# Expert layers' attention: queries and keys in separate stacks, fetched by SyncE, with the first split, clears and writes rearranged

## The chip, the cores and the metric

The kernel runs on one core of a Trainium2 chip. The metric is the device time of one execution in microseconds, the median of three runs. Of two kernels the one with the smaller time is the faster.

## What is computed

The model is a chain of eight layers on 1024 tokens of width 128 in x, arranged for the kernel as SEQS = 8 sequences of 512 rows. Two of the layers are expert layers, and each begins with causal attention of 16 heads of width 8 and rotary positions. That attention is the part that the change touches:

```python
def _rotate_half(x):
    x1, x2 = jnp.split(x, 2, axis=-1)
    return jnp.concatenate([-x2, x1], axis=-1)
...
def _attention(x, wq, wk, wv, wo):
    ...
    q = q * cos + _rotate_half(q) * sin
    k = k * cos + _rotate_half(k) * sin
    scores = jnp.einsum('bhqd,bhkd->bhqk', q, k) * scale
    causal = jnp.triu(jnp.ones((S, S), bool), k=1)
    scores = jnp.where(causal, -jnp.inf, scores)
    attn = jax.nn.softmax(scores, axis=-1)
    out = jnp.einsum('bhqk,bhkd->bhqd', attn, v)
    ...
h = x + _attention(_rmsnorm(x, g1), wq, wk, wv, wo)
y = h + _moe(_rmsnorm(h, g2), w_router, wg, wu, wd)
```

Everything else of the model is the same in both kernels.

## The kernel before

The stages run one behind the other: gla, ffn, favor, ffn, taylor, moe, ssd, moe. The function `attention_stage` is the first half of each moe stage and so runs twice. Every engine has its own program, written out by hand in order, and engines wait for each other by semaphores. An instruction that waits holds everything that stands behind it on its engine.

A stage goes through 8 sequences s, each of 8 head pairs t (the code also calls a pair p), each pair of 3 units u. For a unit, TensorE (PE) makes the rows of scores by queries (`query_rows`, L1652), VectorE (DVE) takes their largest value (`row_max`, L1331), TensorE makes the scores by keys (`key_rows`, L1693), ScalarE (ACT) takes the exponential (`weigh`, L1522), GpSimd (POOL) masks the diagonal tiles (L1442), and TensorE adds up the weighted values (`sums`, L1718). `query_rows` runs four pairs ahead: at pair t it is at pair t + 4 of the same sequence, and from t = 4 on at pair t - 4 of the next one.

Both scores read `stack`, which holds the queries and keys as three bf16 parts in 48 partitions for each of two heads e (e = 0 from partition 0, e = 1 from 64), for two sequences b = s % 2. It is filled by a detour through DRAM. These are its steps for a sequence s:

- TensorE projects (`project`, L1634), VectorE multiplies by cos and sin (`turn_products`, L1323; n = 0 are queries, n = 1 keys).
- GpSimd splits each into three bf16 parts in five instructions (`split`, L1423 to L1433). In the loop the ten instructions of sequence s + 2 stand at fixed units (t, u), from (5, 2) of sequence s on; the keys' last one is at (0, 2) of sequence s + 1.
- SyncE (SP) writes the parts to `scratch` in DRAM in 6 DMAs for the queries and 6 for the keys (`write_parts`, L1584).
- ScalarE waits until all 12 have landed and fetches the stack back in 2 DMAs of 768 KB, one for each e (`load_stacks`, L1503 and L1505). This stands at (1, 2) in ScalarE's program, in front of the exponentials of pair 2.
- The first query rows of sequence s + 1 wait for the stack. They stand at (4, 0) on TensorE.

SyncE also sends the rows of largest values into `stack`, four DMAs for each quarter m (`send_max`, L1592); `key_rows` waits for them at t = 0, 2, 4 and 6. Its order in a sequence is quarter 1 of this sequence, both `write_parts` of the next, quarters 2 and 3, quarter 0 of the next sequence.

At the start of a stage GpSimd norms the four row tiles of sequence 0 (L1409), clears `stack` and `vals` (L1400 to L1403), splits queries and keys of sequence 0, norms sequence 1 and splits that. TensorE's first instruction waits for all the clears:

```python
pe.wait_ge(set_up, 4)
...
turn_rows(0)
project(0, 0, 4)
for p in range(4):
    for u in range(UNITS):
        query_rows(0, p, u)
    ...
turn_rows(1)
project(1, 0, 4)
```

VectorE runs the statistics of sequence 0, the products of sequence 0, the statistics of the other seven (L272 to L294), the row maxima of the first four pairs, and the products of sequence 1.

## Time and profile before

| | us |
|---|---|
| median of three runs | 3486.18 |
| lowest and highest | 3483.22, 3491.31 |
| the profiled execution | 3484.32 |
| its span | 3482.5 |
| PE busy over the span | 2637.7 (76%) |
| DVE busy | 2211.2 (63%) |
| ACT busy | 1517.6 (44%) |
| POOL busy | 737.8 (21%) |

The profiled execution lies 1.2 us outside of its span, and 1.9 us below the median. The busy shares are averages over stages with different limits. The first attention stage lies between 1555 and 2030 us of the span, the second between 2722 and 3200. A row of the timeline gives the start, the duration, the engine, the line, the operation with its output and inputs, how many instructions are merged, and in brackets how long the engine sat idle before and what ended that. SPq and ACTq rows are the issuing of DMAs by SyncE and ScalarE, not the transfers.

### The profile page before, as it was taken

How to read it: one execution, taken by the hardware profiler on the slowest of the kernel's cores; microseconds unless marked ns; L12 is line 12 of the kernel's file. 1: busy time of each engine (PE TensorE's matmuls, PEld its weight loads, DVE VectorE, ACT ScalarE, POOL GpSimd, SP SyncE). 2: the span in 40 equal slices, each digit the busy share in tenths (PEclk: the TensorE clock that was granted, in tenths of full speed). 3: DMA queues.
4: the chain of work that ended last, by engine and by line, in shares of the span. 5: the costliest groups of instructions: out<-in, count | busy, mean ns of one | idle time of the engine just before them, and what ended most of it. 6: DMA issues, size and time to landing. Idle time of an engine off the chain costs nothing. (4 is left out here: it accounts for less than half of the span.)

```text
span 3482.5 us, 57709 instructions
## 1 busy us (share of the span) xinstructions
PE 2637.7 (76%) x19328; PEld 1539.0 (44%) x19328; DVE 2211.2 (63%) x6876; ACT 1517.6 (44%) x2337; POOL 737.8 (21%) x1110
## 2 busy tenths in 40 slices
PE   5886977774979999944777769946777277776896
PEld 2333645553634444421222347835666122222785
DVE  4345856667866676645766746667777467665664
ACT  2433533332545555531544546633343045445564
POOL 0000000000000000004555445320000255453643
PEclk9897999997999999975887869967776578887898
DMA  2000000000000000043233103310000142330233
GB/s 96 0 0 0 0 1 0 0 0 1 0 1 1 0 0 0 0 148 73 51 61 74 38 23 101 88 29 0 0 0 0 37 74 51 61 74 2 83 94 86
DMA packets 110657, 117.38 MB, mean 34 GB/s; under 512 B 14352, under 2 KB 102416, under 8 KB 108304
## 3 DMA queue, kind: packets, MB, share of 16 engines
q1 hardware_dynamic: 100240, 73.18, 7.7%
q10 hardware_dynamic: 2048, 25.17, 4.6%
q0 software_dynamic: 8192, 16.79, 1.7%
q8 instruction: 97, 1.59, 0.2%
q14 instruction: 80, 0.66, 0.1%
HBM read 60.82 MB, written 53.74 MB: 33 GB/s over the span
## 5 line engine op out<-in xcount | busy, mean ns | idle before, releaser
L1331 DVE CUSTOM_DVE_ANT_0 bank<-bank,late 128x512 f32<-128x512 f32 (+3 forms) x1024 | 473.4, 521 | 253.5 <-PE bank L1652 251.3
L1522 ACT ACTIVATE attn_weights<-bank 128x1024 f32<-128x1024 f32 (+1 forms) x384 | 338.8, 882 | 328.3 <-PE bank L1693 252.9
L1409 POOL TENSOR_SCALAR attn_xr<-x,attn_outer_mean_var,attn_outer_rstd 128x128 f32<-128x128 f32 x64 | 50.8, 797 | 1542.8 <-DVE attn_outer_rstd L294 1542.8
L1442 POOL TENSOR_SCALAR_AFFINE_SELECT attn_weights<-attn_weights 128x256 f32<-128x256 f32 x512 | 203.2, 410 | 377.4 <-ACT attn_weights L1522 373.2
L1693 PE MATMUL bank<-attn_stack 50*128 50x512 bf16 (+3 forms) x1024 | 154.4, 340 | 139.7 <-ACT attn_weights L1522 139.0
L1718 PE MATMUL bank<-attn_weights,attn_vals 128*32 128x512 f32 (+3 forms) x2048 | 238.8, 572 | 7.0 <-POOL attn_weights L1442 3.9
L1652 PE MATMUL bank<-attn_stack 48*128 48x512 bf16 (+3 forms) x1024 | 156.8, 348 | 109.1 <-DMA attn_stack<-attn_scratch 94.2
L1101 ACT ACTIVATE taylor_weights<-bank,consts 128x1024 f32<-128x1024 f32 (+1 forms) x192 | 176.3, 969 | 111.7 <-PE bank L1161 111.7
L1038 DVE SCALAR_TENSOR_TENSOR taylor_weights<-taylor_weights,early 128x1024 f32<-128x1024 f32 (+1 forms) x192 | 191.7, 1039 | 6.3 <-ACT taylor_weights L1101 2.5
L1051 DVE RECIPROCAL taylor_den<-taylor_den 128x512 f32<-128x512 f32 x32 | 107.3, 3353 | 124.7 <-ACT taylor_den L1107 124.7
L2030 DVE TENSOR_TENSOR moe_prod<-bank,moe_gate 128x384 f32<-128x384 f32 x184 | 102.5, 557 | 128.2 <-ACT moe_gate L2133 125.1
L2095 POOL DMA_INDIRECT moe_picked<-slot_rows_out,moe_slot x128 | 122.6, 958 | 170.8 <-DMA slot_rows_out<-moe_result 131.0
L2223 PE MATMUL bank<-late,moe_prodT 128*128 x1104 | 154.2, 275 | 2.6 <-ACT moe_prodT L2137 2.6
L1652 PEld LDWEIGHTS bank<-attn_stack 48*128 48x128 bf16 x1024 | 45.5, 99 | 239.2 <-DMA attn_stack<-attn_scratch 98.9
L1169 PE MATMUL bank<-taylor_weights,taylor_vals 128*32 128x512 f32 (+3 forms) x2048 | 151.1, 435 | 0.0
L1331 DVE DVE_READ_ACCUMULATOR2_ANT attn_biggest<- 128x1 f32 x1024 | 143.9, 141 | 0.0
L2223 PEld LDWEIGHTS bank<-late,moe_prodT 128*128 128x128 f32 x1104 | 137.9, 191 | 8.5 <-issue 4.5
L2086 POOL DMA_INDIRECT slot_rows_in<-moe_hr,moe_slot x128 | 124.8, 975 | 59.8 <-issue 43.9
L1693 PEld LDWEIGHTS bank<-attn_stack 50*128 50x128 bf16 x1024 | 46.0, 100 | 201.1 <-ACT attn_weights L1522 162.6
L2137 ACT COPY moe_prodT<-bank 128x384 f32<-128x384 f32 x184 | 88.1, 479 | 101.5 <-PE bank L2232 99.2
L2199 PE MATMUL bank<-expert_parts,moe_parts 128*128 x368 | 121.9, 331 | 1.8 <-ACT moe_parts L2127 1.1
L2200 PE MATMUL bank<-expert_parts,moe_parts 128*128 x368 | 121.3, 330 | 0.0
(442 smaller groups left out, 6011.8 us busy)
## 6 DMA issues: line engine op xcount, KB each, us to landing
attn_stack<-attn_scratch ACTq DMA_DIRECT2D x32, 768.0 KB
attn_scratch<-attn_parts SPq DMA_DIRECT2D x64, 192.0 KB
moe_xin<-slot_rows_in SPq DMA_DIRECT2D x184, 64.0 KB
slot_rows_out<-moe_result SPq DMA_DIRECT2D x184, 64.0 KB
attn_scratch<-attn_parts SPq DMA_DIRECT2D x64, 128.0 KB
attn_scratch<-attn_parts SPq DMA_DIRECT2D x64, 64.0 KB
attn_stack<-attn_max_rows SPq DMA_DIRECT2D x256, 2.0 KB
slot_rows_in<-zero SPq DMA_DIRECT2D x2, 1984.0 KB, 20.1
```

What stands on the lines that cost most here:

```text
L1038: nc.vector.scalar_tensor_tensor(part(n, side, b), part(n, side, b), 0.5, causal(b), ALU.add, ALU.mult).then_inc(weight_ready, 1)
L1101: nc.scalar.activation(part(n, side, b), k.psum[:, 2 * side:2 * side + 2, 0:USED[b]], ACT.Square, bias=k.const(4.0 / 32.0 ** 0.5), scale=C ...
L1169: last = mm(bank[32 * g:32 * g + 32, j * P:512], stationary(j, n * GROUP + g), weights[:, n % 2, g, FLAT[b] + c:FLAT[b] + c + 512 - j * P] ...
L1331: last = nc.vector.tensor_tensor_reduce(rows[:, e, c:c + n], rows[:, e, c:c + n], w("attn_future")[:, 512 - n:512], -1.0, 3e38, ALU.add, A ...
L1442: last = nc.gpsimd.affine_select(own, own, [[0, 2], [1, P]], ALU.is_ge, 0.0, base=0, channel_multiplier=-1)
L1522: nc.scalar.activation(weights[:, p % SLOTS, :, FLAT[u]:FLAT[u] + USED[u]], p_score[:, :, 0:USED[u]], ACT.Exp, scale=SCALE).then_inc(weigh ...
L1652: last = mm(rows[:, e, c:c + (i + 1) * P], stack[own, b, p, 0, i * P:(i + 1) * P], stack[own, b, p, 1, 0:(i + 1) * P], start=True, stop=True)
L1693: last = mm(p_score[:, e, c:c + 512 - j * P], stack[own, b, p, 1, j * P:(j + 1) * P], stack[own, b, p, 0, j * P:512], start=True, stop=True)
L1718: last = mm(p_sum[32 * c:32 * c + 32, j * P:512], vals[:, j * HEADS + h, (1 - e_of_rows) * VW:(3 - e_of_rows) * VW], weights[:, (2 * m + c ...
L2086: nc.gpsimd.indirect_dma_start(out=rows_in[part][:, :], out_offset=at, in_=hr[:, row, :], in_offset=None).then_inc(sent[part], 16)
L2095: nc.gpsimd.indirect_dma_start(out=picked[:, n, row % PLACES, :], out_offset=None, in_=rows_out[part][:, :], in_offset=at).then_inc(fetche ...
L2223: ins = mm(p_down[:, 0:P], prodT[:, i % 2, m * P:(m + 1) * P], w("moe_wd")[:, bass.ds(owners[i] + m * P, P)], start=(m == 0), stop=(m == H ...
```

## The change

The stack's axes are turned: `stack[:, b, n, pair, :]` holds queries (n = 0) and keys (n = 1) apart, and `scratch` likewise, so that each can be written and fetched alone. SyncE issues all fetches; ScalarE's `load_stacks` is gone. A fetch is 2 DMAs for queries and 2 for keys, each of half the size, with half as long a run in each partition. In the loop SyncE fetches the queries of the next sequence behind `send_max(s, 1)`, writes its keys, and fetches these; the queries of the sequence after that are written at the end of the sequence. GpSimd's split steps are put in another order, all five of the queries first ((5, 2) to (7, 0)), then the keys ((7, 1) to (0, 2)).

At the start VectorE does the clears and the split of sequence 0's keys, ScalarE writes those keys, TensorE waits only for the first of the four clears' signals (the identity), the stack of sequence 0 comes in two pieces (the first two pairs, then six), and the projection of sequence 1 stands in front of the first query rows.

```diff
@@ sizes and signals
-    STACK_DMAS, PART_DMAS = 2, 6
+    STACK_DMAS, PART_DMAS, FIRST_PAIRS = 4, 6, 2
-        stack = sb("stack", [P, 2, PAIRS, 2, 512], BF16)
+        stack = sb("stack", [P, 2, 2, PAIRS, 512], BF16)
-        scratch = nc.dram_tensor(f"attn{n_stage}_scratch", (2, 2, 6, 64, 2, 512), BF16, kind="Internal").ap()
+        scratch = nc.dram_tensor(f"attn{n_stage}_scratch", (2, 2, 2, 6, 64, 512), BF16, kind="Internal").ap()
@@ vector
+                def clear():
+                    for n in range(2):
+                        nc.vector.memset(stack[:, n, 1, :, :].bitcast(F32), BOTH_ONES).then_inc(set_up, 1)
+                    nc.vector.memset(vals[:, :, :], 0.0).then_inc(vals_cleared, 1)
+                    dve.wait_ge(vals_cleared, 1)
+                    nc.vector.memset(vals[:, :, VW + D:VW + D + 1], 1.0).then_inc(set_up, 1)
+
+                def split_first_keys():
+                    dve.wait_ge(qk_read, 4)
+                    rest, own = qk[:, 1, :], parts[:, 1, :, :]
+                    step = Steps(dve, first_split, 0, 4)
+                    step(nc.vector.tensor_tensor(rest, rest, turned[:, 1, :], ALU.add))
+                    step(nc.vector.tensor_copy(own[:, 0, :], rest))
+                    step(nc.vector.tensor_tensor(rest, rest, own[:, 0, :], ALU.subtract))
+                    step(nc.vector.tensor_copy(own[:, 1, :], rest))
+                    nc.vector.tensor_tensor(own[:, 2, :], rest, own[:, 1, :], ALU.subtract).then_inc(part_ready[1], 1)
+                    step.end()
+
+                clear()
                 turn_products(0, 0, 0, 2)
                 turn_products(0, 1, 0, 2)
+                split_first_keys()
                 outer.statistics(dve, 1)
+                turn_products(1, 0, 0, 2)
+                turn_products(1, 1, 0, 2)
                 for p in range(4):
...
-                turn_products(1, 0, 0, 2)
-                turn_products(1, 1, 0, 2)
@@ gpsimd
-                    if s == 0:
-                        clear()
-                    for n in range(2):
+                    for n in range(s + 1):
                         split(s, n, 0, 5)
@@ scalar
+                def write_first_keys():
+                    act.wait_ge(part_ready[1], 1)
...
                 take_turned(0)
+                write_first_keys()
                 outer.first_guesses(act, 1)
+                take_turned(1)
+                take_max(0, 0)
                 act.wait_ge(set_up, 4)
-                load_stacks(0)
-                take_max(0, 0)
-                take_turned(1)
...
-                            if at == (1, 2) and front(s + 1):
-                                load_stacks(s + 1)
@@ sync
+                def load_stack(s, n, first, last, landed):
+                    sp.wait_ge(written[n], (s + 1) * PART_DMAS * 16)
+                    if s < 2:
+                        sp.wait_ge(set_up, 3)
+                    else:
+                        sp.wait_ge(score_done, unit(s - 2, PAIRS - 1, UNITS - 1))
+                    for e in range(2):
+                        sp.dma_start(stack[64 * e:64 * e + ROWS, s % 2, n, first:last, :].rearrange("p n c -> p (n c)"),
+                                     scratch[s % 2, n, e].rearrange("j (d n) c -> (j d) n c", n=PAIRS)[:, first:last, :].rearrange("p n c -> p (n c)")).then_inc(landed, 16)
+
+                write_parts(0, 0)
                 for n in range(2):
-                    write_parts(0, n)
+                    load_stack(0, n, 0, FIRST_PAIRS, first_pairs)
+                for n in range(2):
+                    load_stack(0, n, FIRST_PAIRS, PAIRS, stack_ready[0])
+                write_parts(1, 0)
                 send_max(0, 0)
                 for s in range(SEQS):
                     send_max(s, 1)
                     if front(s + 1):
-                        for n in range(2):
-                            write_parts(s + 1, n)
+                        load_stack(s + 1, 0, 0, PAIRS, stack_ready[(s + 1) % 2])
+                        write_parts(s + 1, 1)
+                        load_stack(s + 1, 1, 0, PAIRS, stack_ready[(s + 1) % 2])
                     for m in range(2, QUADS):
                         send_max(s, m)
                     if s + 1 < SEQS:
                         send_max(s + 1, 0)
+                    if front(s + 2):
+                        write_parts(s + 2, 0)
@@ tensor
-                pe.wait_ge(set_up, 4)
+                pe.wait_ge(set_up, 1)
...
                 turn_rows(0)
                 project(0, 0, 4)
+                turn_rows(1)
+                project(1, 0, 4)
                 for p in range(4):
...
-                turn_rows(1)
-                project(1, 0, 4)
```

SyncE's DMAs in the loop, before, around one sequence. The first row is quarters 2 and 3, quarter 0 of the next sequence and its quarter 1; then come the writes of queries and keys (12, of which the first three stand here), then the next quarters:

```order
L1592 DMA attn_stack<-attn_max_rows 2x512 x16
L1584 DMA attn_scratch<-attn_parts 64x3x512
L1584 DMA attn_scratch<-attn_parts 64x2x512
L1584 DMA attn_scratch<-attn_parts 64x512
...
L1592 DMA attn_stack<-attn_max_rows 2x512 x16
```

The same place now. The first row is quarters 2 and 3 and quarter 0 of the next sequence; then the queries' writes (6, three shown), quarter 1, the queries' fetch, the keys' writes (6, three shown), the keys' fetch, and the next quarters:

```order
L1604 DMA attn_stack<-attn_max_rows 2x512 x12
L1596 DMA attn_scratch<-attn_parts 64x3x512
L1596 DMA attn_scratch<-attn_parts 64x2x512
L1596 DMA attn_scratch<-attn_parts 64x512
...
L1604 DMA attn_stack<-attn_max_rows 2x512 x4
L1613 DMA attn_stack<-attn_scratch 48x4096 x2
L1596 DMA attn_scratch<-attn_parts 64x3x512
L1596 DMA attn_scratch<-attn_parts 64x2x512
L1596 DMA attn_scratch<-attn_parts 64x512
...
L1613 DMA attn_stack<-attn_scratch 48x4096 x2
L1604 DMA attn_stack<-attn_max_rows 2x512 x12
```

The queries' writes moved ahead of quarter 1, and two fetches stand in SyncE's queue, one on each side of the keys' writes, both in front of quarter 2.

VectorE at the start of a stage, before. L294 ends the statistics of sequence 0; of the four products two stand here, and L272 begins the statistics of the other seven sequences:

```order
L181 TENSOR_TENSOR attn_outer_rstd<-attn_outer_tmp,attn_outer_guess 128x4
L294 TENSOR_TENSOR attn_outer_rstd<-attn_outer_rstd 128x4
L1323 TENSOR_TENSOR attn_qk<-bank,late 128x512
L1323 TENSOR_TENSOR attn_turned<-bank,late 128x512
...
L272 BN_STATS attn_outer_stats<-x 128x6 x28
```

The same place now:

```order
L294 TENSOR_TENSOR attn_outer_rstd<-attn_outer_rstd 128x4
L1364 MEMSET attn_stack 128x2048 x2
L1365 MEMSET attn_vals 128x3072
L1367 MEMSET attn_vals 128x64
L1324 TENSOR_TENSOR attn_qk<-bank,late 128x512
...
L1373 TENSOR_TENSOR attn_qk<-attn_qk,attn_turned 128x512
L1374 CAST attn_parts<-attn_qk 128x512
L1375 TENSOR_TENSOR attn_qk<-attn_qk,attn_parts 128x512
L1376 CAST attn_parts<-attn_qk 128x512
L1377 TENSOR_TENSOR attn_parts<-attn_qk,attn_parts 128x512
L272 BN_STATS attn_outer_stats<-x 128x6 x28
```

The clears stand in front of the first products, and the keys' split between the products and the statistics of the other seven sequences.

## Rows read from the trace of the kernel before

**Rows 1.** Source view of L1522: what ended ScalarE's idle time (us, times)

```profile
  DMA attn_scratch<-attn_parts: 74.9, 14
```

**Rows 2.** Timeline, start of the first expert layer (columns as told above)

```profile
1560.81 3.14 POOL L1409 TENSOR_SCALAR attn_xr<-x,attn_outer_mean_var,attn_outer_rstd 128x128 f32<-128x128 f32 x4 [1100.40 <-DVE attn_outer_rstd L294]
1563.90 3.54 POOL L1400 MEMSET attn_stack<- 128x2048 f32 x2
1570.59 1.08 PE L239 MATMUL bank<-resident,attn_xr 128*128 128x128 f32 x4 [49.03 <-POOL attn_vals L1403]
1574.73 0.69 DVE L1323 TENSOR_TENSOR attn_qk<-bank,late 128x512 f32<-128x512 f32 x1 [14.03 <-PE bank L1634]
1579.56 5.50 DVE L272 BATCH_NORM_STATS2 attn_outer_stats<-x 128x6 f32<-128x128 f32 x28
1581.08 1.15 POOL L1433 TENSOR_TENSOR attn_parts<-attn_qk,attn_parts 128x512 bf16<-128x512 f32 x1
1582.26 8.89 SPq L1584 DMA_DIRECT2D attn_scratch<-attn_parts  x12
1591.19 3.13 POOL L1409 TENSOR_SCALAR attn_xr<-x,attn_outer_mean_var,attn_outer_rstd 128x128 f32<-128x128 f32 x4 [3.92 <-DVE attn_outer_rstd L294]
1593.06 0.83 ACTq L1505 DMA_DIRECT2D attn_stack<-attn_scratch  x2
1606.00 1.03 PE L1652 MATMUL bank<-attn_stack 48*128 48x512 bf16 x6 [27.09 <-DMA attn_stack<-attn_scratch]
1619.87 1.11 PE L239 MATMUL bank<-resident,attn_xr 128*128 128x128 f32 x4
1628.13 1.02 ACT L1522 ACTIVATE attn_weights<-bank 128x1024 f32<-128x1024 f32 x1 [6.33 <-PE bank L1693]
```

**Rows 3.** DMA queues over 1582 to 1594, then 1594 to 1607 us: packets, MB, share

```profile
q1 hardware_dynamic: 1728, 1.57, 57.7%
q10 hardware_dynamic: 128, 1.57, 75.4%
```

**Rows 4.** Timeline of sequence 1 of the first expert layer

```profile
1679.40 1.02 ACT L1522 ACTIVATE attn_weights<-bank 128x1024 f32<-128x1024 f32 x1 [0.63 <-PE bank L1693]
1681.14 2.02 SPq L1592 DMA_DIRECT2D attn_stack<-attn_max_rows  x4
1683.28 8.96 SPq L1584 DMA_DIRECT2D attn_scratch<-attn_parts  x12
1684.39 1.16 POOL L1433 TENSOR_TENSOR attn_parts<-attn_qk,attn_parts 128x512 bf16<-128x512 f32 x1
1694.13 0.78 ACTq L1505 DMA_DIRECT2D attn_stack<-attn_scratch  x2
1695.02 1.02 ACT L1522 ACTIVATE attn_weights<-bank 128x1024 f32<-128x1024 f32 x1 [6.31 <-DMA attn_scratch<-attn_parts]
1696.52 2.14 SPq L1592 DMA_DIRECT2D attn_stack<-attn_max_rows  x4
1707.13 0.39 PE L1652 MATMUL bank<-attn_stack 48*128 48x512 bf16 x2 [2.54 <-DMA attn_stack<-attn_scratch]
1707.57 0.10 PEld L1693 LDWEIGHTS bank<-attn_stack 50*128 50x128 bf16 x2 [0.35 <-DMA attn_stack<-attn_max_rows]
1708.24 1.02 ACT L1522 ACTIVATE attn_weights<-bank 128x1024 f32<-128x1024 f32 x1 [3.01 <-PE bank L1693]
```

**Rows 5.** Timeline of sequence 7, ScalarE: exponentials of pairs 0 and 4

```profile
1982.04 1.03 ACT L1522 ACTIVATE attn_weights<-bank 128x1024 f32<-128x1024 f32 x1 [0.85 <-PE bank L1693]
2004.34 1.02 ACT L1522 ACTIVATE attn_weights<-bank 128x1024 f32<-128x1024 f32 x1 [0.63 <-PE bank L1693]
```

**Rows 6.** Timeline: one VectorE cast beside GpSimd, and the same cast later

```profile
1635.44 1.16 POOL L1433 TENSOR_TENSOR attn_parts<-attn_qk,attn_parts 128x512 bf16<-128x512 f32 x1
1635.57 1.05 DVE L1342 CAST attn_big_parts<-attn_biggest 128x16 bf16<-128x16 f32 x1
1688.90 0.16 DVE L1342 CAST attn_big_parts<-attn_biggest 128x16 bf16<-128x16 f32 x1
```

69 lines of the change are left out of this document (33 added, 36 removed).

## The prediction

> **What bounds the kernel now.** I read first what ended ScalarE's idle time in the attention stages, then the timeline of one start and of one sequence, then what the DMA queues moved.
>
> The exponentials were held 14 times, 74.9 us in all, not by scores but by a transfer into scratch [rows 1]: that is `load_stacks`, which stands in ScalarE's order and waits for SyncE's writes, 5.4 us each, seven times in each of the two layers. Sequence 1 of the first layer shows what it does [rows 4]. Call the first exponential of a sequence T, here 1679.40. The keys' last split step ends at 1685.55 (T+6.2). The twelve writes are issued from 1683.28 and have landed at 1694.13, where ScalarE issues the fetch and goes on, 6.31 us late. The fetch takes until 1707.13, where TensorE, 2.54 us idle, gets its first query rows of the next sequence, and pair 4's exponential starts at 1708.24, T+28.8. So the fetch costs twice, on ScalarE and then on TensorE, and the chain split, write, fetch sets T+28.8. What the engines alone need for the same stretch is seen in sequence 7, which fetches nothing: 1982.04 to 2004.34, 22.3 us [rows 5].
>
> At a stage's start TensorE stands still until GpSimd's clears are over at 1570.59, and then 27.09 us until the stack has landed at 1606.00; the first exponential is at 1628.13 [rows 2].
>
> The sum goes against the profiled execution, 3484.3 us, 1.9 below the median of the runs shown.
>
> **The start, step by step** [rows 2].
> - Clears off GpSimd: the four normed rows are done at 1563.9, so the transposes start at 1564.0 and not at 1570.6, 6.6 earlier, and what TensorE paces up to the last product with it: 1573.0, not 1579.6.
> - The clears on VectorE are 7232 elements a partition. No memset of that size runs on VectorE here. GpSimd took 6.6 us for them; at VectorE's 0.69 us for 512 elements they would be 9.7. I take 8, nearer to a plain stream without a second input. They run from 1560.8 to 1568.8, beside the transposes and the first projection, which ends at 1568.1 (1574.73 less 6.6). The 0.7 us left over (nothing to 2.4) is made up while TensorE paces the products, so I cost them at nothing, 1 us at the worst.
> - The keys' split on VectorE: three two-input operations of 0.69 and two casts, between 0.16 [rows 6] and 0.69, at 0.4: 2.9 us. GpSimd splits the queries at the same time, and there the trace warns: a VectorE cast that takes 0.16 us took 1.05 beside a GpSimd split step, and ended when that did (1636.62 against 1636.60) [rows 6]. Up to three of GpSimd's steps are still to come then, so I add 2.5 (none to 3.2). The statistics start at 1578.5 instead of 1579.56.
> - Those statistics and the four normed rows behind them, 1579.56 to 1594.3, come 1 us earlier: 1593.3. Now sequence 1's projection stands here and takes what the first one did, 8.4 us (1570.59 to the last product's start): query rows can begin at 1601.7.
> - The stack is no longer late: queries split by about 1577, keys by 1578.5. Even all twelve writes at 10.8 us from 1577 (1582.26 to 1593.06) and a whole fetch behind them at 12.9 end at 1600.7. Were that cover gone, the two-piece fetch would still hold only pairs 2 to 7, which come 7 us later.
> - Query rows take 13.9 us as before (1606.00 to 1619.87), to 1615.6. Then the projection used to cover the sending of the largest values; now key rows meet it bare. No row shows how soon it lands after issue; between nothing and 4 us, I take 2. First exponential 1617.8 instead of 1628.1: 10.3 us gained, with ends 7 and 13.
>
> A rule of the Trainium skill reaches further than the row on the cast. SBUF — State Buffer, section "SBUF: two separate sides", says that VectorE and GpSimd share a port pair as an exclusive lock, taken by VectorE's two-port modes and also by its two-input operations when GpSimd reads. By it the adds collide as well as the casts; without it the start would gain 12.8, not 10.3.
>
> **The loop, step by step** [rows 3, 4].
> - ScalarE's wait goes entirely. It is no gain in itself: the chain to the next stack is late next.
> - SyncE, around T: the queries' last split step is now at (7, 0), which by three exponentials a pair lies about T-1. Six writes are half of 8.96 us to issue, until T+3.5; they land 6.4 after the first issue (10.85 for twelve, less the half of the issuing), T+5.4. Quarter 1's largest values take 2.0 us to issue, behind the writes: T+5.5. Its reader is two pairs off. So the queries' fetch leaves at T+5.5.
> - A fetch: 13.0 us for 1.57 MB, of which the 16 engines' work is 75.4% of a 13 us stretch, 9.8. Half the bytes are 4.9, and with the other 3.2 as before 8.1. The queries' data are done at about T+11.4.
> - The keys' writes are issued from T+6.3 to T+10.8. Do they go beside that fetch or behind it? The nearest row: largest values issued from 1696.52, on the other queue, kept TensorE waiting until 1707.57, just behind the fetch that had been issued before them. I take behind: twelve writes are 57.7% of 12 us, 6.9, so six are 3.5: T+14.9, and landed at T+15.8. Beside it would be T+12.5.
> - The keys' fetch, 8.1: T+23.9. The exponential of pair 4 comes 1.1 later (1708.24 less 1707.13): T+25.0 against T+28.8, 3.8 us for each of sequences 1 to 6.
> - Sequence 0 has no queries' write left ahead of quarter 1 there, and so fetches at about T+3.6: 5.3.
> - Queued behind SyncE's wait for the keys' writes is quarter 2's sending; it now leaves at T+16.6 (before T+17.1) and lands behind the fetch, as before.
> - Pairs 4 to 7 and pair 0 stay as they are. GpSimd's steps at pair 0 are three as before, at pair 7 a little longer by one add for two casts; its masks there have room.
>
> Sum: start 2 x 10.3 = 20.6, sequence 0 2 x 5.3 = 10.6, sequences 1 to 6 12 x 3.8 = 45.6; 76.8 us. 3484.3 - 76.8 = 3407.5, and with the 1.9 up to the median I forecast **3409**. With 2.5 to 5.3 a sequence and 7 to 13 a start its own range is 3386 to 3437. The times below are on the median's scale too.
>
> **Rivals.**
> - *The stack is never late.* If the keys' writes run beside the queries' fetch, they land at T+12.5, the stack at T+20.6, and pair 4 could start at T+21.7: the engines' 22.3 then decide. 14 x 6.5 + 20.6 = 112: 3374. For it: writes and fetches go opposite ways, and were never seen together. Against: the largest values above.
> - *The loop gives nothing.* The queries' write comes late (GpSimd lags at pair 7), or all transfers on one queue stretch each other by the 3.8 us; ScalarE's stall is then TensorE's. Only the start is left: 3466. For it: TensorE's wait for the stack is a plain continuation of the chain; against: 13 us of fetch must no longer start after all twelve writes.
> - *Slower.* The fetch's time goes with the number of its runs and not with their length: 48 partitions of half the length take 13 us again, twice in a row. The queries' data are done at T+17.5, the keys' writes land at T+21.9, the stack at T+34.9: 7.2 us lost in each of 14 sequences, 20.6 won: 3566. It decides from 10.8 us a fetch on (3.8 and a fourteenth of 20.6 over two fetches). Against it: the writes moved the same 1.57 MB in 1728 packets with 6.9 us of the engines' time, the fetch in 128 packets with 9.8 [rows 3]; the count of packets isn't what costs.
> - *It doesn't do what it says.* ScalarE or TensorE stays held at the old places: within 0.2%, 3486.
>
> On the third, the Trainium skill has a rule (SBUF — State Buffer, "Door 1: The DMA port swizzle"): partitions 0 to 63 reach only eight of sixteen ports, some 196 GB/s measured there. By it these fetches are port-bound and half the bytes take half the time; the 1.57 MB in 9.8 us here are 160 GB/s, which agrees.
>
> **How the numbers follow.** Forecast 0.58, stack never late 0.20, loop gives nothing 0.14, slower 0.05, nothing changed 0.03. The range reaches up into the third case and down through most of the second: 3370 to 3450. A measurement of this kernel tells 0.2%, 7 us, from no change. Faster 0.92, same 0.03, slower 0.05.
>
> **What the profile after would show.** ScalarE's idle time ended by scratch writes gone; first query rows about 4 us earlier and first exponential about 10; TensorE still idle before the first query rows of the next sequence, some 2 to 3 us, ended by the fetch, with pair 4 at T+25. If that wait is gone and pair 4 at T+22, the writes ran beside the fetch. VectorE's five split operations should take longer than 0.69 where GpSimd's steps lie. I am wrong if a half fetch takes well over 8 us, or if the query rows of the start still wait for the stack.

## The result, and the profile after

The changed kernel takes 3356.91 us (median of 4 runs, 3353.23 to 3357.60), the kernel before took 3484.70 beside it: a ratio of 0.9634, 95% interval 0.9608 to 0.966. That is 128 us less. The forecast was 3409 in a range of 3370 to 3450: the direction was right, the gain was 128 instead of the 77 forecast, and the time lies below the range. The profiled execution of after has a span of 3351.4 us (3482.5 before).

What ends ScalarE's idle time before the exponentials, and TensorE's before the query rows, in the source views of L1534 and L1683 of the changed kernel (releaser: us, times):

```profile
  PE bank L1724: 220.3, 304
  DMA attn_stack<-attn_scratch: 9.2, 13
```

The 74.9 us of [rows 1] are gone from the first view, and TensorE hardly waits for the stack now: 9.2 us, where the same view of before has 193.2 in 32. The view counts a wait twice, once at the weight load and once at the product, and the 193.2 have the two starts in them. Counted at the products alone and without the starts, before has 14 waits of 2.9 us on average, after has 6 of 3.9 us together. The forecast had said that 2 to 3 us of such a wait would be left in each sequence.

Timeline of the start in the changed kernel (start, duration, engine, line, operation, in brackets the idle time before and its end):

```profile
1561.00 1.76 DVE L1364 MEMSET attn_stack<- 128x2048 f32 x1 [0.49 <-DVE attn_outer_rstd L294]
1563.89 1.09 PE L239 MATMUL bank<-resident,attn_xr 128*128 128x128 f32 x4 [42.71 <-POOL attn_xr L1423]
1565.49 2.62 DVE L1365 MEMSET attn_vals<- 128x3072 f32 x1 [0.59 <-issue]
1572.74 1.42 DVE L1373 TENSOR_TENSOR attn_qk<-attn_qk,attn_turned 128x512 f32<-128x512 f32 x1
1574.95 1.52 DVE L1375 TENSOR_TENSOR attn_qk<-attn_qk,attn_parts 128x512 f32<-128x512 f32 x1
1577.57 1.64 DVE L272 BATCH_NORM_STATS2 attn_outer_stats<-x 128x6 f32<-128x128 f32 x8
1592.35 1.11 PE L239 MATMUL bank<-resident,attn_xr 128*128 128x128 f32 x4 [20.37 <-POOL attn_xr L1423]
1599.95 0.61 PE L1683 MATMUL bank<-attn_stack 48*128 48x512 bf16 x6
1616.97 1.02 ACT L1534 ACTIVATE attn_weights<-bank 128x1024 f32<-128x1024 f32 x1 [4.78 <-PE bank L1724]
```

Transposes at 1563.89, statistics at 1577.57, first query rows at 1599.95 without a wait for the stack, first exponential at 1616.97: each within 1.8 us of the forecast, and 11.2 us before the one in [rows 2].

Timeline of sequence 1 of the first expert layer (T = 1658.53), which answers to [rows 4]:

```profile
1657.09 3.91 SPq L1596 DMA_DIRECT2D attn_scratch<-attn_parts  x6
1658.53 1.02 ACT L1534 ACTIVATE attn_weights<-bank 128x1024 f32<-128x1024 f32 x1 [0.63 <-PE bank L1724]
1663.28 0.81 SPq L1613 DMA_DIRECT2D attn_stack<-attn_scratch  x2
1663.59 1.16 POOL L1447 TENSOR_TENSOR attn_parts<-attn_qk,attn_parts 128x512 bf16<-128x512 f32 x1
1664.77 3.92 SPq L1596 DMA_DIRECT2D attn_scratch<-attn_parts  x6
1671.84 0.77 SPq L1613 DMA_DIRECT2D attn_stack<-attn_scratch  x2
1678.47 0.39 PE L1683 MATMUL bank<-attn_stack 48*128 48x512 bf16 x2
1679.82 1.02 ACT L1534 ACTIVATE attn_weights<-bank 128x1024 f32<-128x1024 f32 x1 [0.63 <-PE bank L1724]
```

The keys' writes are issued 1.5 us behind the query fetch and have landed at 1671.84 (T+13.3), where SyncE fetches the keys. The next sequence's first query rows start at T+19.9 without waiting, and pair 4 at T+21.3.

The same sequence in three stretches, T to pair 4, pair 4, pairs 5 to 7: first before, then after (columns: from:to, length, busy time and count of PE, PEld, DVE, ACT, POOL, granted clock, DMA share, GB/s):

```profile
1679.40:1708.24 28.84, 19.47 (x164) 7.89 (x160) 17.86 (x75) 13.15 (x17) 16.04 (x28) 0.75 0.60 111
1708.24:1715.50 7.26, 7.26 (x59) 2.58 (x56) 3.54 (x17) 4.39 (x7) 2.37 (x5) 0.81 0.01 3
1715.50:1730.30 14.80, 11.43 (x98) 3.95 (x101) 14.41 (x58) 8.47 (x11) 9.72 (x18) 1.00 0.01 3
```

```profile
1658.50:1679.80 21.30, 17.90 (x164) 7.46 (x163) 17.23 (x71) 13.27 (x17) 15.42 (x29) 0.84 0.68 149
1679.80:1685.65 5.85, 5.85 (x59) 2.21 (x54) 4.41 (x20) 4.34 (x6) 3.00 (x6) 1.00 0.02 4
1685.65:1700.50 14.85, 11.48 (x98) 3.98 (x102) 14.50 (x57) 8.50 (x11) 9.66 (x17) 1.00 0.02 4
```

The first stretch lost 7.5 us, pairs 5 to 7 nothing. Pair 4 lost 1.4: TensorE runs the same 59 products without a gap in both, at a granted clock of 0.81 before and 1.00 after.

Over the first layer, by the starts of ScalarE's exponentials (means over sequences 1 to 6):

| | forecast | measured |
|---|---|---|
| start to first exponential | 10.3 | 11.2 |
| sequence 0 | 5.3 | 9.7 (51.3 to 41.6) |
| T to pair 4, each of sequences 1 to 6 | 3.8 | 6.1 (28.48 to 22.34) |
| pair 4, each | 0 | 1.6 (7.24 to 5.65) |
| the layer, up to sequence 7 | 38.4 | 66.6 |

The span shrank by 131.1 us, so the second layer and what follows it hold the other 64.5.

### The profile page after: what moved, and what is told of

It is laid out like the page before. It is cut to its first block and busy times, and to the rows that moved or that the text cites. A ratio compares the mean times of both kernels' runs of the same rounds, so it can differ in the third digit from the quotient of the medians.

```text
span 3351.4 us, 57769 instructions
## 1 busy us (share of the span) xinstructions
PE 2601.3 (78%) x19328; PEld 1533.1 (46%) x19328; DVE 2237.7 (67%) x6894; ACT 1517.8 (45%) x2337; POOL 714.0 (21%) x1092
## 5 line engine op out<-in xcount | busy, mean ns | idle before, releaser
L1534 ACT ACTIVATE attn_weights<-bank 128x1024 f32<-128x1024 f32 (+1 forms) x384 | 338.5, 882 | 221.0 <-PE bank L1724 220.3
L1749 PE MATMUL bank<-attn_weights,attn_vals 128*32 128x512 f32 (+3 forms) x2048 | 218.2, 528 | 3.1 <-DVE attn_turned L1324 3.1
L1683 PE MATMUL bank<-attn_stack 48*128 48x512 bf16 (+3 forms) x1024 | 149.2, 332 | 24.8 <-DVE attn_biggest L1332 19.8
L2230 PE MATMUL bank<-expert_parts,moe_parts 128*128 x368 | 122.2, 332 | 1.9 <-ACT moe_parts L2158 1.2
L2231 PE MATMUL bank<-expert_parts,moe_parts 128*128 x368 | 121.6, 331 | 0.0
L2232 PE MATMUL bank<-expert_parts,moe_parts 128*128 x368 | 121.3, 330 | 0.0
```

The source lines that it names most:

```text
L1534: nc.scalar.activation(weights[:, p % SLOTS, :, FLAT[u]:FLAT[u] + USED[u]], p_score[:, :, 0:USED[u]], ACT.Exp, scale=SCALE).then_inc(weigh ...
L1749: last = mm(p_sum[32 * c:32 * c + 32, j * P:512], vals[:, j * HEADS + h, (1 - e_of_rows) * VW:(3 - e_of_rows) * VW], weights[:, (2 * m + c ...
L2230: mm(bank[:, 0:HIDDEN], parts[:, i % 4, 0, :], k.expert_parts[:, 0, bass.ds(at, HIDDEN)], start=True, stop=False)
L2231: mm(bank[:, 0:HIDDEN], parts[:, i % 4, 0, :], k.expert_parts[:, 1, bass.ds(at, HIDDEN)], start=False, stop=False)
L2232: return mm(bank[:, 0:HIDDEN], parts[:, i % 4, 1, :], k.expert_parts[:, 0, bass.ds(at, HIDDEN)], start=False, stop=True)
```

## The experiments

Two theories were set against each other. **Arrival**: the stack comes earlier than forecast, and with TensorE no longer idle pair 4 keeps its clock; the expectations give as its reason that the keys' writes run beside the fetch, which is looked at by itself below. **Stall**: what was gained beyond the forecast is ScalarE's stand at the fetch, and the stack's arrival hardly counts. All edits are to the changed kernel; its 3356.91 us are what they are compared with. The table has the median, the ratio to the kernel before with its interval, the means over sequences 1 to 6 of the first layer, and the waits on the fetch in the whole run as the source view of the query rows adds them up (each counted twice, as said above; in the first row and with the old start the two starts are among them).

| kernel | us | ratio | T to pair 4 | pair 4 | wait on fetch: us, times |
|---|---|---|---|---|---|
| before | 3484.70 | | 28.48 | 7.24 | 193.2, 32 |
| after | 3356.91 | 0.9634 (0.9608 to 0.966) | 22.34 | 5.65 | 9.2, 13 |
| writes behind fetch | 3422.09 | 0.9827 (0.9798 to 0.9856) | 25.42 | 7.11 | 122.8, 28 |
| the same, 12 products | 3420.08 | 0.9796 (0.9773 to 0.9819) | 25.96 | 7.22 | 90.2, 28 |
| the same, 30 products | 3405.18 | 0.9773 (0.9736 to 0.9809) | 25.71 | 5.65 | 27.3, 18 |
| one fetch | 3401.55 | 0.9767 (0.9738 to 0.9796) | 25.07 | 7.38 | 73.0, 27 |
| late writes | 3422.61 | 0.9827 (0.9798 to 0.9857) | 26.03 | 7.21 | 113.8, 28 |
| ScalarE fetches | 3440.72 | 0.9874 (0.9845 to 0.9903) | 29.73 | 5.60 | 2.4, 3 |
| old start | 3385.02 | 0.9691 (0.9665 to 0.9716) | 22.01 | 5.85 | 143.7, 18 |
| TensorE's order | 3358.80 | 0.9618 (0.9595 to 0.9641) | 21.93 | 6.86 | 21.4, 17 |
| early keys | 3359.23 | 0.9642 (0.9607 to 0.9677) | 23.26 | 5.65 | none |
| early keys and order | 3360.02 | 0.9640 (0.9605 to 0.9675) | 23.11 | 6.17 | none |
| spare products | 3348.13 | 0.9618 (0.9586 to 0.965) | 21.63 | 7.17 | 74.7, 28 |
| early keys, spare products | 3325.29 | 0.9551 (0.9524 to 0.9579) | 20.60 | 5.90 | 26.7, 22 |

### The writes behind the fetch

```diff
                         load_stack(s + 1, 0, 0, PAIRS, stack_ready[(s + 1) % 2])
+                        sp.wait_ge(stack_ready[(s + 1) % 2], (s + 1) // 2 * STACK_DMAS * 16 + 32)
                         write_parts(s + 1, 1)
```

> Edit of the changed kernel: after it has issued the fetch of the next sequence's query half, SyncE waits until that has landed before it issues the keys' six writes; all else stays. This puts in place what the prediction assumed (writes behind the fetch). Theory A, stack arrival: the extra gain over the forecast came because the writes run beside the fetch, so that the keys' half is there before TensorE wants it. Then the distance from a sequence's first exponential to that of pair 4 goes from 21.3 us to 22.5-25, pair 4 itself goes back from 5.8 us to about 7.2 (TensorE idles before it and its granted clock drops), TensorE's waits on the fetch go from 9.2 us to over 35 us in all, and the whole comes to 3385-3425 us. Rival B, stall: the extra gain came from ScalarE no longer standing at the fetch in the middle of pair 1, and when the stack arrives hardly counts. Then under 15 us more: 3357-3372.

3422.09 us: 65 more. Sequence 1 of this kernel (T = 1664.71), timeline, and the windows view of its pair 4:

```profile
1669.75 0.81 SPq L1613 DMA_DIRECT2D attn_stack<-attn_scratch  x2
1676.38 3.92 SPq L1596 DMA_DIRECT2D attn_scratch<-attn_parts  x6
1682.12 0.77 SPq L1613 DMA_DIRECT2D attn_stack<-attn_scratch  x2
1688.75 0.61 PE L1684 MATMUL bank<-attn_stack 48*128 48x512 bf16 x2 [2.27 <-DMA attn_stack<-attn_scratch]
...
1689.88:1697.61 7.73, 7.73 (x59) 2.59 (x56) 3.71 (x17) 4.37 (x7) 2.36 (x5) 0.74 0.01 3
```

Here every piece stands alone: a half fetch takes 6.6 us (1669.75 to 1676.38, and from 1682.12 to 1688.75), six writes 5.7. From the query fetch's issue to the keys' fetch it is 12.4 us, in the changed kernel 8.6 (1663.28 to 1671.84). That looks as if reads and writes ran beside each other, but their packets did not. The DMA view of the changed kernel, first from the query fetch's issue to 1668.20, then from there to the keys' fetch (packets that start there, their bytes, and how many are small):

```profile
DMA packets 120, 0.79 MB, mean 161 GB/s; under 512 B 20, under 2 KB 24, under 8 KB 24
DMA packets 881, 0.80 MB, mean 218 GB/s; under 512 B 112, under 2 KB 880, under 8 KB 880
```

A half fetch is 96 packets of 8 KB, six writes are 768 packets of 1 KB. All 96 of the fetch start in the first 4.9 us, and none of the writes' (the other 24 are 4-byte packets and the largest values); the writes' all start in the 3.6 us behind. In all 14 such places of the run the first packet of the writes comes 4.1 to 5.1 us behind the fetch's issue, whether they were issued 0.9 or 3.0 us behind it. So the writes went behind the fetch, as the forecast took it, but for the fetch's last packets, which are still on their way when the writes begin. What ran beside the fetch is the writes' issuing: mostly queued by then, their packets take 3.1 us, where in this kernel they start 1.3 us after the issue and take 4.1.

That this kernel has the stack at T+24.0, forecast T+23.9, is two errors that cancel: its edit waits for the fetch to land, so that the writes have landed at T+17.4 and not at T+15.8, and a half fetch takes 6.6 us and not 8.1. Its total agrees with its parts: 14 sequences x (3.1 up to pair 4 + 1.5 in pair 4) = 64. So arrival holds in that the stack's time decides, though not in its reason; stall, as a theory of the whole, is out.

### TensorE kept at work while it waits

The kernel above, with 12 and then 30 products ahead of the wait for the stack, into the bank that the rows overwrite:

```diff
+                    if s > 0 and p == 0 and u == 0:
+                        for _ in range(6):
+                            for e in range(2):
+                                own = slice(64 * e, 64 * e + ROWS)
+                                mm(p_rows[n % 2][:, e, :], stack[own, 1 - b, 0, PAIRS - 1, 0:P], stack[own, 1 - b, 1, PAIRS - 1, :], start=True, stop=True)
```

> Edit of the kernel with the writes behind the fetch (3422 us): TensorE runs 12 products of 512 columns into the bank of the next rows, overwritten by them, just ahead of its wait for the next sequence's stack; nothing else changes. The rows arrive as late as there. Theory A, clock: pair 4 takes 7.2-8.2 us instead of 5.83 where TensorE stood idle for the stack, since its clock is then granted at half; kept at work it stays near 5.83 while the start of pair 4 stays at T+24-26: 1.5-2 us a sequence less, 3395-3410 us. Rival: pair 4 is long because the late rows put VectorE behind, whatever the clock: 3418-3435 us, pair 4 still over 7 us.

3420.08 us, and pair 4 still takes 7.22. That looks like the rival, but the rows show that the trial was too small. Sequence 1, TensorE, and its pair 4:

```profile
1686.27 1.46 PE L1680 MATMUL bank<-attn_stack 48*128 48x512 bf16 x12
1689.18 0.39 PE L1689 MATMUL bank<-attn_stack 48*128 48x512 bf16 x2 [1.45 <-DMA attn_stack<-attn_scratch]
...
1690.02:1697.41 7.39, 7.39 (x59) 2.55 (x52) 3.79 (x17) 4.36 (x7) 2.36 (x5) 0.77 0.01 3
```

The 12 products took 1.46 us and left 1.45 of idle time, and the clock still fell. So it was repeated with `range(15)`:

> The kernel with the writes behind the fetch, with 30 instead of 12 products ahead of TensorE's wait for the stack: with 12 these ended 1.4 us before the stack came, the granted clock fell to 0.5 two microseconds later, and pair 4 still took 7.4 us (3420 us). With 30 (about 3.6 us) TensorE works until the rows are there. Theory A, clock: pair 4 at 5.8-6.2 us, and, where the products end after the stack has come, 0.5-1 us later; 3395-3415 us. Rival: pair 4 is long for the late rows themselves: over 7 us still, 3418-3440 us.

3405.18 us, 17 less than without products (the two intervals overlap a little, so the rows have to decide). TensorE's row of the products, the rows behind them, and pair 4:

```profile
1689.30 3.40 PE L1680 MATMUL bank<-attn_stack 48*128 48x512 bf16 x30
1692.54 0.38 PE L1689 MATMUL bank<-attn_stack 48*128 48x512 bf16 x2
...
1693.42:1699.25 5.83, 5.83 (x59) 2.21 (x52) 3.74 (x17) 4.34 (x7) 2.36 (x5) 1.00 0.00 1
```

The rows come as late as before (T+25.7), yet pair 4 takes 5.83 us in each of sequences 0 to 5 of the first layer. In sequences 1 to 3 of the second the products ended too early, TensorE still waited 1.9 to 3.3 us, and there pair 4 takes 6.8 to 8.1. Its length is the granted clock's, and the clock falls for TensorE's idle time ahead of it. So a late stack costs twice: the wait, and 1.5 us on average in the pair behind it.

### Where the fetch stands

One fetch for both halves behind the keys' writes; the same with the query writes in the chain as well; and the fetch back on ScalarE:

```diff
-                        load_stack(s + 1, 0, 0, PAIRS, stack_ready[(s + 1) % 2])
                         write_parts(s + 1, 1)
+                        load_stack(s + 1, 0, 0, PAIRS, stack_ready[(s + 1) % 2])
                         load_stack(s + 1, 1, 0, PAIRS, stack_ready[(s + 1) % 2])
```

> Edit of the changed kernel: SyncE writes the next sequence's key parts first and fetches queries and keys together behind them; the query writes still go out a sequence early. Theory A: keys written about 7 us after their issue at T+4.75, both halves fetched in about 8 us from T+12, there at about T+20, which is about where the engines arrive by themselves: 3350-3372 us, T to pair 4 at 21-22 us. Rival C: the early fetch of the query half is itself what the loop lives on; then the stack comes 3 us or more later than in the changed kernel, pair 4 starts at T+24 or later: 3395-3430. Rival B (stall) expects no difference: 3350-3364.

3401.55 us, 45 more: theory A's 3350 to 3372 failed, and the early fetch of the queries counts. GpSimd finishes the keys behind its masks, so their writes left at T+8.9 in sequence 2 (1716.16), and the stack came at T+24.6:

```profile
1716.16 3.93 SPq L1596 DMA_DIRECT2D attn_scratch<-attn_parts  x6
1731.93 0.61 PE L1683 MATMUL bank<-attn_stack 48*128 48x512 bf16 x2 [2.78 <-DMA attn_stack<-attn_scratch]
```

```diff
+                        write_parts(s + 1, 0)
                         write_parts(s + 1, 1)
...
-                    if front(s + 2):
-                        write_parts(s + 2, 0)
```

> Edit of the changed kernel: in the loop SyncE writes both halves of the next sequence after this sequence's second max-row transfer, and then fetches both, so that the twelve writes and the whole fetch stand in one chain again, while ScalarE still fetches nothing. Theory A: the twelve writes take about 14 us from T+4.75 as they did before the change, the fetch about 8: stack at T+27, pair 4 at T+27-28, pair 4 itself 7.2 us: +14 x (6 + 1.4) = about +100: 3430-3475 us. Rival B (stall): ScalarE's stand at the fetch made most of the old sequence length, and it stays gone here: 3357-3405.

3422.61 us, below what arrival gave (3430 to 3475) and above the stall's 3405. SyncE fetches the queries 8.3 us after the first issue in sequence 3 (1766.73 to 1775.07), since it waits for their own six writes alone, and the keys at 1776.81, 10.1 after it; [rows 4] have nothing fetched before 10.9. T to pair 4 is 26.0.

```diff
-                        load_stack(s + 1, 0, 0, PAIRS, stack_ready[(s + 1) % 2])
                         write_parts(s + 1, 1)
-                        load_stack(s + 1, 1, 0, PAIRS, stack_ready[(s + 1) % 2])
...
+                            if at == (1, 2) and front(s + 1):
+                                for n in range(2):
+                                    load_stack(s + 1, n)
```

> Edit of the changed kernel: ScalarE fetches both halves after its third exponential of pair 1, as before the change, waiting there for the scratch writes; SyncE writes only (queries a sequence early, keys after the second max rows). Theory A: keys written by T+12, so ScalarE stands there about 2 us, the fetch of about 8 us ends near T+20, in time; the stand of 2 us delays pair 2 by 1-2 us, part of which the engines make good by pair 4: 3357-3390 us. Rival B (stall): ScalarE's stand costs most of what the loop gained beyond the forecast, 4 us a sequence or more: 3410 us or more.

3440.72 us: the rival's side, 84 more. The source view of the exponentials, and in sequence 2 the keys' writes, ScalarE's two fetches (queries, then keys) and the exponential behind them:

```profile
  DMA attn_scratch<-attn_parts: 99.9, 12
...
1716.14 3.93 SPq L1607 DMA_DIRECT2D attn_scratch<-attn_parts  x6
1718.62 0.91 ACTq L1554 DMA_DIRECT2D attn_stack<-attn_scratch  x2
1726.29 0.78 ACTq L1554 DMA_DIRECT2D attn_stack<-attn_scratch  x2
1727.18 1.02 ACT L1534 ACTIVATE attn_weights<-bank 128x1024 f32<-128x1024 f32 x1 [8.02 <-DMA attn_scratch<-attn_parts]
```

ScalarE stands for 8 us in pair 1, where theory A had 2, and here the stack is there before it is wanted (2.4 us of waits in the whole run), so nothing hides the stand: T to pair 4 is 29.7, pair 4 5.6. Part of the stand is the kernel's own doing. ScalarE's fetch of the queries stands on another queue than SyncE's writes of the keys, and the two do share the time; the DMA view from 1718.62 to 1726.29 (queue, packets, MB, share) has both:

```profile
q10 hardware_dynamic: 128, 0.79, 46.0%
q1 hardware_dynamic: 623, 0.56, 38.5%
```

The six writes take 10.1 us to land (1716.14 to 1726.29), where they take 5.7 alone. So this run puts more on the stand than the 5.4 us that ScalarE stood before the change.

A stall and a late transfer in one chain hide each other in part. An estimate: the old loop with the new start would be at about 3457 us (3484.70 less the 28 that the next section finds for the start). Against that taking away the stall alone (late writes) gives about 34 us, taking away the lateness alone (ScalarE fetches, with the longer stand) about 16, and the change, which took both, 100.

### The start alone, and the collision in it

The start put back, the loop kept (cut to its core; SyncE, ScalarE and TensorE's first lines go back with it):

```diff
-                clear()
                 turn_products(0, 0, 0, 2)
                 turn_products(0, 1, 0, 2)
-                split_first_keys()
                 outer.statistics(dve, 1)
-                turn_products(1, 0, 0, 2)
-                turn_products(1, 1, 0, 2)
...
+                    if s == 0:
+                        clear()
+                    for n in range(2):
+                        split(s, n, 0, 5)
...
-                turn_rows(1)
-                project(1, 0, 4)
                 for p in range(4):
...
+                turn_rows(1)
+                project(1, 0, 4)
```

> Edit of the changed kernel: the start is put back as it was before the change (clears on GpSimd ahead of the transposes, both halves of sequence 0 split on GpSimd, written and fetched as one by SyncE, sequence 1 projected behind the first query rows), the loop stays as changed. The prediction's terms: the start gives 10.3 us a layer, so this should be 20.6 us slower than the changed kernel plus what sequence 0 loses: 3376-3384 us. Reading of the two traces: first exponential 11.2 us a layer later, the first sequence a little longer (the queries of sequence 1 are written within sequence 0): 3379-3400 us. Rival: start and loop hang together (sequence 1's projection in the middle of sequence 0 makes sequence 1's stack late again): over 3400.

3385.02 us, 28 more by the medians (20 by the ratios to the kernel before): the first exponential of the first layer is at 1627.21, 10.2 us later, and the first sequence takes 48.9 us instead of 41.6. So of the 128 us the start holds some 28, counting what it gives sequence 0, and the loop alone about 100; the forecast had 31 for start and sequence 0, and 46 for the rest. The two splits are not quite the same: with the old start sequence 0 still keeps 2.4 us of its gain (51.3 to 48.9).

```diff
                     dve.wait_ge(qk_read, 4)
+                    dve.wait_ge(part_ready[0], 1)
                     rest, own = qk[:, 1, :], parts[:, 1, :, :]
```

> Edit of the changed kernel: VectorE begins the split of the first keys only when GpSimd has split the first queries, so that the two don't run at once. The prediction put 2.5 us on their collision. If the overlap is what stretches VectorE's two longest steps (1.42 and 1.52 us), these come down to about 0.7 each; the split starts 2-3 us later, and the first exponential comes 0-2 us later than 1616.97. Rival: these steps are that long by themselves, the first exponential then comes about 3 us later.

Timeline, VectorE, the two steps that took 1.42 and 1.52 us in the changed kernel:

```profile
1575.36 0.69 DVE L1374 TENSOR_TENSOR attn_qk<-attn_qk,attn_turned 128x512 f32<-128x512 f32 x1 [2.88 <-POOL attn_parts L1448]
1576.54 0.69 DVE L1376 TENSOR_TENSOR attn_qk<-attn_qk,attn_parts 128x512 f32<-128x512 f32 x1
```

Alone they take 0.69 each. The collision is 1.6 us of these two steps and 1.9 of the whole split, which ends 4.8 us after its start in the changed kernel and 3.0 here (the forecast added 2.5); waiting it out moves the first exponential to 1617.95, 1.0 later. The one time taken was 3366.71 us, too few runs to say more. The rule of the Trainium skill that the prediction cited (SBUF — State Buffer, "SBUF: two separate sides"), by which VectorE's two-input operations collide with GpSimd's reads too, agrees with these rows.

### What is left of a sequence

The forecast took the 22.3 us of [rows 5] for what the engines need. Five kernels ask whether that is so.

```diff
+                            if (t, u) == (1, 1) and s > 0:
+                                turn_sums(s - 1, 1)
+                            if (t, u) == (3, 1) and s > 0:
+                                output(s - 1)
+                            if (t, u) == (7, 1):
+                                sums(s, 2, (3, 2))
                             key_rows(s, t, u)
```

> Edit of the changed kernel: TensorE's order alone. Three pieces of work that stand behind the second key rows of pairs 1, 3 and in pair 6 (the transpose of the sums, the output product, the last sums of quad 2) go ahead of the second key rows of pairs 1, 3 and 7, where TensorE waits 1.4, 1.0 and about 1 us for ScalarE. If TensorE is what bounds the loop now (35 us busy of 42), the gaps are filled and 1-2.4 us a sequence fall away, more where the granted clock no longer falls in pair 2: 3310-3345 us. Rival: ScalarE's and VectorE's chain bounds these pairs, and the moved work delays the key rows: 3352-3375 us.

3358.80 us, no gain: the rival's number, but not its reason. In sequences 1 and 4 pairs 0 to 2 did come down to 15.1 us, but then TensorE stood for the stack (sequence 1, T = 1657.56), and pair 4 took 7.4:

```profile
1677.56 0.39 PE L1683 MATMUL bank<-attn_stack 48*128 48x512 bf16 x2 [1.92 <-DMA attn_stack<-attn_scratch]
```

The stack comes at T+20, the moment at which the changed kernel's TensorE wants it. So the stack was given more room (GpSimd's steps packed into pairs 5 to 7, both writes at the end of a sequence, both fetches behind the second max rows):

```diff
                                 if at == (5, 2):
-                                    split(s + 2, 0, 0, 1)
+                                    split(s + 2, 0, 0, 3)
                                 if at == (6, 0):
-                                    split(s + 2, 0, 1, 2)
+                                    split(s + 2, 0, 3, 5)
...
-                        write_parts(s + 1, 1)
...
                     if front(s + 2):
-                        write_parts(s + 2, 0)
+                        for n in range(2):
+                            write_parts(s + 2, n)
```

> Edit of the changed kernel: GpSimd packs its ten splitting steps of the next but one sequence into pairs 5 to 7, so that the keys' parts are done near T+0 to T+2 instead of T+6.2 to T+7.7 of the next sequence; SyncE writes both halves before the second max rows and fetches both halves right behind these. The stack is then there some 4 us earlier than the T+18.5 of the changed kernel. Reading of the last runs: the changed kernel's stack comes just before TensorE wants it, so that only sequences in which TensorE is fast (pairs 0 to 2 in 15 us) gain: 3335-3360 us. Rival: GpSimd's masks come later by the packed steps, the sums wait for them, and the max rows go out behind twelve writes: 3362-3400 us.

> Both edits together: TensorE's order with three pieces moved into its gaps, and the keys split and written earlier. With the order alone pairs 0 to 2 came at full clock in some sequences (5.9, 4.2, 5.1 us) and pair 4 then stood for the stack (a wait of 1.9 us, pairs 3 and 4 at 6.1 and 7.4 us). If the stack's arrival is what took that gain back, it shows here: T to pair 4 19.5-21 us, pair 4 at 5.8 us, 40-41.5 us a sequence, 3310-3345 us. Rival (masks and max rows late, as for the kernel with early keys alone): 3355-3400 us.

3359.23 and 3360.02 us. No wait for the stack is left in either, and nothing is gained; the first is at the end of its range, the second expectation failed outright. Pairs 0 to 2 stayed at 18 to 19.5 us. What was left to try is the clock, so TensorE was kept at work there too:

```diff
-                def query_rows(s, p, u):
+                def query_rows(s, p, u, extra=0):
...
+                    for _ in range(extra):
+                        for e in range(2):
+                            own = slice(64 * e, 64 * e + ROWS)
+                            mm(rows[:, e, :], stack[own, b, 0, p, 0:P], stack[own, b, 1, p, :], start=True, stop=True)
...
-                                query_rows(*ahead, u)
+                                query_rows(*ahead, u, {(1, 1): 5, (1, 2): 1, (2, 0): 1, (3, 1): 4, (7, 1): 4, (7, 2): 4, (0, 0): 1}.get((t, u), 0))
```

> Edit of the changed kernel: TensorE runs 2 to 10 spare products of 512 columns, overwritten by the rows that follow in the same bank, ahead of query rows in pairs 0 to 3 and 7, where the trace shows it waiting 0.3 to 1.4 us for ScalarE or VectorE, or shortly before such a wait. Nothing else changes. Theory A, clock: pairs 0 and 2 take 7.2 and 6.4 to 7.3 us because the clock is granted at half after these waits, against 5.7 and 5.1 in the sequences where it isn't; kept at work TensorE keeps the clock, and 1.5 to 3.5 us a sequence fall away, unless the stack's arrival at T+18 to 20 takes part of it back: 3305-3345 us. Rival: pairs 0 and 2 are bound by ScalarE and VectorE, the spare products only delay the rows: 3360-3390 us.

> The same spare products in the kernel whose keys are split and written earlier, where the trace shows no wait on the stack at all and yet 3359 us. If the clock alone bounds pairs 0 to 3, this gains as much as the products can give, 2-4 us a sequence: 3295-3335 us, below the changed kernel with the same products by what the stack takes back there. If ScalarE, VectorE or GpSimd bound it: 3358-3390 us.

3348.13 us, between its two ranges, and 3325.29, within the clock's. Windows of sequence 3 of the first layer, pairs 0 and 1, then pair 2: the changed kernel, and the one with early keys and spare products:

```profile
1744.21:1755.77 11.56, 9.31 (x84) 3.87 (x80) 9.38 (x39) 6.84 (x9) 8.81 (x16) 0.82 0.81 168
1755.77:1762.20 6.43, 6.30 (x60) 2.35 (x56) 3.79 (x17) 3.81 (x6) 4.08 (x8) 0.79 0.79 177
```

```profile
1742.02:1752.52 10.50, 9.33 (x98) 4.26 (x102) 8.52 (x36) 6.82 (x10) 6.81 (x15) 1.00 0.57 126
1752.52:1757.59 5.07, 4.95 (x60) 2.05 (x54) 4.25 (x19) 3.78 (x6) 4.24 (x9) 1.00 1.02 160
```

At full clock pairs 0 to 2 take 15.0 us (spare products alone) and 15.6 (with early keys) in every one of sequences 1 to 6, against a mean of 18.2. With spare products alone the stack, at T+19.7 to T+21.3, takes most of it back (74.7 us of waits, pair 4 at 7.2); with the keys early as well the gain stays. That kernel beats both: 0.9551 (0.9524 to 0.9579) against 0.9634 (0.9608 to 0.966), intervals apart. The spare products alone are not told from the changed kernel.

## Why the prediction fell short

- **Right:** the start, to a microsecond (11.2 against 10.3). The clears took 6.1 us on VectorE and cost nothing, the projection stood at 1592.4, worked out at 1593.3. Right only in size are the 2 us for the landing of the max rows: the key rows at 1616.23 stood behind a query row that VectorE held up for 1.1 us, and did not wait for the max rows. Start and sequence 0 together, 31 forecast, are 20 to 28 by the run with the old start.
- **Right:** which chain sets T to pair 4, and that ScalarE's wait is gone. "It is no gain in itself" holds for the kernel before, where the late stack stood behind it; as a general statement it does not, as ScalarE's fetch shows with 84 us.
- **Right:** "I take behind" for the keys' writes. Their packets start when the fetch's have all started, or nearly so.
- **The step that failed is the size of the chain behind it**, from the queries' fetch to the stack: T+5.5 to T+23.9 forecast, T+4.8 to T+19.8 measured. Two of its terms were too long. The keys' writes had landed at T+13.3, not T+15.8: the fetch left 0.75 earlier, and both had landed 8.6 us after its issue, not 10.3, since the writes' packets began while the fetch's last ones were still on their way and then took 3.1 us, not 3.5. Half a fetch took 6.6 us, not 8.1: the 3.2 us beside the engines' work came from a whole fetch and were kept for a half, but half the bytes took half of the whole's 13.0. With 4.0 us less the stack is there before TensorE wants it, and the engines' 22.3 us decide in place of 25.0.
- **The rival "the stack is never late"** (0.20) named this outcome, but for a reason that did not come: beside the fetch. The prediction's sign for it, "If that wait is gone and pair 4 at T+22, the writes ran beside the fetch", does not tell the two apart; wait and time came out so with the writes behind.
- **Missed:** "Pairs 4 to 7 [...] stay as they are". This term was put at nothing. Pair 4 gave 1.6 us a sequence, because TensorE no longer idles ahead of it. That is why even the rival's 3374 was too high: 14 x 1.6 = 22 less is 3352, the measured 3357 within a few.
- **Looser than thought:** the 22.3 us of [rows 5] came out to the tenth (22.34), but are not what the engines need. In the same sequence 7 the kernels with spare products take 19.05.

The range should have reached the rival and what hung on it.

## What to carry to other kernels

Split a chain of write and fetch into pieces, and issue the writes of the next piece while the fetch of the first still runs: the queue keeps its order, but the issuing and the wait for a landing are hidden (3.8 us a sequence here). Let an engine issue the fetch that has nothing else to wait for. Two transfers that together take less time than one after the other need not have run beside each other: count the packets by size in short windows before you call it an overlap. Cost a wait of TensorE not by its length alone but also by the clock of the work behind it; look at the granted clock of the stretch that follows. And before a stretch is called the engines' own time, check that its clock is full.

## What the runs showed of the hardware

- A fetch and the writes issued behind it on SyncE's one queue moved their packets in the order of issue, with some overlap at the seam: the writes' first packet came 4.1 to 5.1 us behind the fetch's issue in all 14 places, the two together took 8.6 us in sequence 1, and 12.4 where the writes were issued only after the fetch had landed. The Trainium skill says, in DMA: Bandwidth & Descriptors, "Two DMAs through the same engine are not ordered", that descriptors in one queue of a DMA engine start in order but are pipelined; the trace agrees.
- On two queues a fetch and writes did share the time: six writes on SyncE's took 10.1 us to land beside a fetch of half a stack on ScalarE's, 5.7 alone.
- The clock fell from 1.00 to half (1.2 GHz) behind a wait of 1.36 us in sequence 1 of the changed kernel: the trace has it at half from 1666.35 on, and a pair of products of 512 columns, 0.39 us before, takes 0.63 (rows below). A wait of 0.96 us at 1676.74 left it full, and so, in sequence 1 of the second layer of the kernel with the writes behind the fetch, did one of 1.36 (pairs 0 to 2 in 15.0 us): behind waits of this length it falls often, not always. In the kernel with 12 products it fell behind 1.45 us. It stayed full in pairs 0 to 2 where products filled the waits, whatever their results were for.

```profile
1663.16 0.39 PE L1683 MATMUL bank<-attn_stack 48*128 48x512 bf16 x2
1665.36 0.39 PE L1724 MATMUL bank<-attn_stack 50*128 50x384 bf16 x4 [1.36 <-ACT attn_weights L1534]
1667.06 0.63 PE L1683 MATMUL bank<-attn_stack 48*128 48x512 bf16 x2
```

- VectorE cleared 2048 words a partition in 1.76 us and 3072 in 2.62, 0.86 ns a word; GpSimd's two rows of 2048 took 3.54 together [rows 2], the same pace.
